# Stores issued from ScalarE's queue, loads alone on SyncE's, in a pairwise bilinear kernel

### Which function is being tuned?

```python
row_idx, col_idx = np.triu_indices(16, k=1)        # 120 pairs of fields
p = emb_inputs[:, row_idx]                         # (4096, 120, 256) float32
q = emb_inputs[:, col_idx]
out = jnp.einsum('bpe,pef->bpf', p, weight) * q + bias
```

### Which lines change?

ScalarE issues each unit's store, after a wait for its own bias addition; SyncE issues the loads in the same order as before, held back only by the raw weight slots. `LOAD_LEAD` goes.

```diff
-LOAD_LEAD = 9
...
             load(due for due in LOADS if due[0] <= 1)
             sp.dma_start(bias_sb[:], bias).then_inc(bias_loaded, 16)
-            load(due for due in LOADS if 1 < due[0] < LOAD_LEAD)
-
-            for u, (n, halves, rows) in enumerate(UNITS):
-                load(due for due in LOADS if due[0] == n + LOAD_LEAD)
-                sp.wait_ge(biased, u + 1)
-                sp.dma_start(out[OUT_INDEX[n], :, halves, rows], result[:, u % RESULT_SLOTS, halves, rows]).then_inc(
-                    stored[u % RESULT_SLOTS], 16)
+            load(due for due in LOADS if due[0] > 1)
...
                 added.then_inc(biased, 1)
+                act.wait_ge(biased, u + 1)
+                act.dma_start(out[OUT_INDEX[n], :, halves, rows], result[:, u % RESULT_SLOTS, halves, rows]).then_inc(
+                    stored[u % RESULT_SLOTS], 16)
```

### What did one profiled run look like?

How to read it: one execution, slowest core, us unless ns; L and a number is a source line. 1 busy time by engine, 2 the same in 40 slices (tenths; PEclk the granted TensorE clock), 3 DMA queues, 4 the chain that set the end, 5 groups by cost and what they waited for, 6 DMA issues and landing times.

```text
span 344.9 us, 4718 instructions; the slowest of 8 cores (342.6 to 344.9 us)
## 1 busy us (share of the span) xinstructions
PE 333.3 (97%) x1453; PEld 273.3 (79%) x1453; DVE 218.4 (63%) x217; ACT 161.6 (47%) x242; POOL 150.4 (44%) x66
## 2 busy tenths in 40 slices
PE   3999999999999999999999999999999999999993
PEld 1778888888888888888888888888888888888883
DVE  1998565554555555576557658557576676777783
ACT  0055644455444444536455444555444555444453
POOL 0725543525344353435525444454435535454420
PEclk9699999999999999999999999999999999999998
DMA  6999999999999999999999888886988888887536
GB/s 134 334 304 304 315 311 323 342 343 315 303 338 333 309 331 337 327 323 344 340 334 370 309 308 296 295 312 248 315 280 288 286 308 291 280 284 267 204 140 244
DMA packets 29113, 103.20 MB, mean 299 GB/s; under 512 B 3232, under 2 KB 3872, under 8 KB 29088
## 3 DMA queue, kind: packets, MB, share of 16 engines
q1 hardware_dynamic: 29088, 102.90, 90.7%
HBM read 39.97 MB, written 62.91 MB: 298 GB/s over the span
## 4 chain that ended last, share of the span: by engine, by line
PE 93%; DMA 2%; DVE 2%; issue 1%; ACT 1%; ACTq 0%; SPq 0%; DVEq 0%
PE xw L248 93%; DMA w_raw<-weight 2%; DVE product L216 1%; ACT result L294 1%; DVE x_hi L189 1%; ACTq L94 0%; SPq L159 0%; DVE w_hi L181 0%; DVEq L215 0%; ACTq L292 0%; DVE x_lo L195 0%; DVEq L211 0%; ACTq L290 0%; DVEq L194 0%; DVEq L178 0%
## 5 line engine op out<-in xcount | busy, mean ns | idle before, releaser
L294 ACT ACTIVATE result<-product,bias_sb 128x512 f32<-128x512 f32 (+1 forms) x241 | 160.3, 714 | 160.3 <-DVE product L216 130.2
L232 POOL TENSOR_TENSOR w_lo<-w_raw,w_hi 128x1024 fp32r<-128x1024 f32 (+2 forms) x62 | 150.2, 2423 | 180.1 <-DVE w_hi L181 180.1
L216 DVE TENSOR_TENSOR product<-xw,x_raw 128x1024 f32<-128x1024 f32 (+1 forms) x122 | 147.0, 1206 | 111.9 <-ACT result L294 81.1
L248 PE MATMUL xw<-x_hi,w_hi 128*128 128x512 f32 (+1 forms) x482 | 187.8, 390 | 4.1 <-DVE w_hi L181 4.1
L248 PE MATMUL xw<-x_hi,w_lo 128*128 128x512 f32 (+1 forms) x482 | 188.1, 391 | 0.0
L248 PE MATMUL xw<-x_lo,w_hi 128*128 128x512 f32 (+1 forms) x482 | 187.8, 390 | 0.0
L248 PEld LDWEIGHTS xw<-x_hi,w_hi 128*128 128x128 f32 x482 | 91.0, 189 | 23.7 <-issue 5.0
L248 PEld LDWEIGHTS xw<-x_hi,w_lo 128*128 128x128 f32 x482 | 91.0, 189 | 19.8 <-issue 1.1
L248 PEld LDWEIGHTS xw<-x_lo,w_hi 128*128 128x128 f32 x482 | 91.2, 189 | 19.1
L181 DVE CAST w_hi<-w_raw 128x1024 fp32r<-128x1024 f32 (+2 forms) x62 | 42.0, 679 | 1.5 <-DMA w_raw<-weight 1.5
L195 DVE TENSOR_TENSOR x_lo<-x_raw,x_hi 128x1024 fp32r<-128x1024 f32 (+1 forms) x16 | 20.5, 1280 | 1.4 <-DVE x_hi L189 0.5
## 6 DMA issues: line engine op xcount, KB each, us to landing
out<-result SPq DMA_DIRECT2D x119, 512.0 KB, 9.0
w_raw<-weight SPq DMA_DIRECT2D x59, 512.0 KB, 10.2
x_raw<-x SPq DMA_DIRECT2D x15, 512.0 KB, 12.7
x_raw<-x SPq DMA_DIRECT2D x2, 256.0 KB, 6.5
w_raw<-weight SPq DMA_DIRECT2D x2, 128.0 KB, 7.2
w_raw<-weight SPq DMA_DIRECT2D x1, 256.0 KB, 7.4
out<-result SPq DMA_DIRECT2D x1, 256.0 KB, 3.7
out<-result SPq DMA_DIRECT2D x2, 128.0 KB, 2.6
```

The source lines that it names most:

```text
L216: nc.vector.tensor_tensor(product[:, u % PRODUCT_SLOTS, halves, rows], xw[:, u % PSUM_SLOTS, halves, rows], x_raw[:, j, halves, rows], ALU ...
L232: nc.gpsimd.tensor_tensor(w_lo[:, split, k], w_raw[:, raw, k], w_hi[:, split, k].bitcast(F32), ALU.subtract).then_inc(w_split, 1)
L248: done = nc.tensor.matmul(xw[:, u % PSUM_SLOTS, half, rows], w[:, n % WEIGHT_SLOTS, k, f], xs[:, row, k, rows], start=start and t == 0, st ...
L294: added = nc.scalar.activation(result[:, u % RESULT_SLOTS, half, rows], product[:, u % PRODUCT_SLOTS, half, rows], ACT_IDENTITY, bias=bias ...
```

### How long did it take before?

| what | value |
|---|---|
| device time, median of 3 runs | 347.13 us (346.05 to 369.83) |
| span of the profiled execution, slowest core | 344.9 us (cores 342.6 to 344.9) |
| TensorE busy | 333.3 us (97%) |
| VectorE busy | 218.4 us (63%) |
| ScalarE busy | 161.6 us (47%) |
| GpSimd busy | 150.4 us (44%) |
| moved by DMA | 103.20 MB, mean 299 GB/s |
| store of 512 KB, issue to landing | 9.0 us median, x119 |
| weight load of 512 KB, issue to landing | 10.2 us median, x59 |
| field load of 512 KB, issue to landing | 12.7 us median, x15 |

### What was expected?

The prediction took TensorE to bound the kernel wherever the change acts, with nothing added in the steady stage. Three store issues at the end add 1.0 us: 347.1 + 1.0 = 348.1 us, between 345.0 and 352.0 us.

### Faster or slower?

New time over old: 1.0037, so close to no change.

The kernel after took 347.64 us (median of 20 runs, 346.7 to 371.45) against 346.88 us for the one before (20 runs): ratio 1.0037, 95% interval 1.0024 to 1.0051. It is slower by about a third of a per cent, some 1.0 to 1.3 us.

The account below looks back on a forecast made before the run.

Parts of the forecast that it names:

- TensorE bounds the kernel: Wherever the change acts: TensorE is busy throughout from 100 to 150 and 200 to 250 us, 2.70 us per pair.
- the 1.67 us and some tenths per pair on ScalarE: Steady stage: two bias additions (1.34 us) plus the store issue, and ScalarE's wait on its own result, against 2.70 us.
- nothing at all reaches TensorE: Steady stage: ScalarE's added store issues were to cost TensorE no time.
- three store issues of 0.33 us between the last additions: End of the kernel: three store issues stand between ScalarE's last five additions, 1.0 us more.
- the last issue and its landing follow either way: End of the kernel: the last store's issue and landing come after the additions before and after the change, adding nothing.
- loads come one or two pairs earlier: Steady stage: SyncE no longer holds loads behind a store; nothing waits for them there, worth about nothing.
- The way to a clearly slower time: First 150 us, DMA at its limit: loads take the stores' share, 358 us; slower by over 2% given 0.09.
- the 30 us more: First 150 us: ScalarE's 30.0 us wait for stores to free result slots doubles, in the slower case.
- 19 us of slack: In the slower case: some seven pairs of slack in PSUM and product slots, 7 x 2.7 us, leaving 11 us on TensorE.

### Why was the prediction right: the end cost what it said, by two terms that were both off?

The time forecast was 348.1 us, 1.0 us above the kernel before, called unchanged within 2%; measured were 347.64 us and +0.37%. The main cause is the end of the span. There the bias additions and the store issues of the last units now stand in one line on ScalarE, and from TensorE's last matmul to the end it takes 6.18 us for 5.27 (means of the cores), 0.9 us more. Moving only the last four stores to ScalarE and nothing else made the kernel 1.0024 times as long (1.0003 to 1.0045), with the mean core 0.84 and the shortest 0.96 us later.

*That TensorE bounds the kernel, and that the 1.67 us and some tenths per pair on ScalarE do not reach it.* Right as to ScalarE's turn: with 118 of the stores left on ScalarE, only the last four back on SyncE and the loads held to their old lead, the kernel took 0.9983 of the time before and TensorE 330.2 us on all eight cores. That nothing at all reaches TensorE held on half of the cores: after the change four needed 330.2 us from the first to the last pair, as all did before, and four 330.6 to 333.9.

*That three store issues of 0.33 us between the last additions make 1.0 us, and that the last issue and its landing follow either way.* The sum came out, but by luck: both terms were mis-sized, and their errors cancel. A store between two additions costs 0.57 us of idle time, of which the issue is 0.34, and the overlap of 0.10 us that additions in a row had; three of them made the stretch to the last addition 2.05 us longer, not 1.0. The last issue and its landing did not follow either way: on SyncE the last issue came 0.66 us behind the last addition (mean of the cores), queued behind the earlier issues, on ScalarE 0.08, and it landed 2.05 us after its issue for 2.60. From the last addition to the end 1.15 us came back, where the prediction had nothing. 2.05 - 1.15 = 0.9.

*That loads come one or two pairs earlier and that this is worth about nothing.* They came at most 2.0 us earlier in the mean of the cores, less than the 2.70 us of a pair (3.9 us on any core). That it is worth nothing isn't settled. With the last four stores back on SyncE and the loads still running ahead the kernel took 1.0031 of the time before (1.0007 to 1.0054); with the lead restored as well it took 0.9983 (0.9969 to 0.9997), but on another chip, against the kernel before on it.

*The way to a clearly slower time: the loads' own queue takes the stores' share, ScalarE's wait for result slots doubles, and the 30 us more, less 19 us of slack, cost 11 us.* The wait did more than double on the profiled cores, 30.0 to 68.1 us, and the stores did land later, but at the worst core TensorE lost 3.7 us, and on half of the cores nothing. ScalarE is idle for part of every pair anyway: its wait for products fell by 36.9 us while its wait for slots grew by 38.1, so adding the whole extra wait was wrong. What costs is a round of the slots that takes longer than TensorE's pace, by more than the slack in between takes up. On the worst core a round of six slots took 18.0 to 18.3 us where TensorE needs 6 x 2.70 = 16.2; with the last four stores and the lead put back a slot was held for 17.1 us in the mean between 75 and 125 us, and no core's TensorE lost time. It lasts as long as DMA is full, which is up to about 200 us and not 150: on that core the busy share of the DMA engines was 1.00 from 150 to 200 us and 0.89 from 200 to 250, where TensorE was gapless again. With two more slots, and the last four stores back on SyncE, no core's TensorE lost time.

Open: the whole change costs less than its two parts measured alone (1.0024 for the last four stores and 1.0031 for all the rest, against 1.0037 and 1.0029 for the whole in two comparisons), and the kernel before with only its last four stores moved has such stalls too (up to 1.1 us), so the middle's share in the 1.3 us is not settled. In the second comparison the change delayed the slowest core by 0.86 us, no more than the end explains.

### What carries over to other kernels?

Count the end of the kernel by itself: when an engine issues its own stores, each of them opens a gap between the last pieces that is longer than the issue, and ends their overlap, while a store on another queue costs its turn behind the ones before it; give the last few stores to the engine that is free there. Where DMA is full, compare slots times the pace per unit with a store's whole round, writing and landing; here a slot's hold went from 15.3 to 17.9 us between 75 and 125 us, and six slots cover 16.2. Of an engine's waits only the part counts that goes beyond the time it would have been idle. And before a wait in one trace is called the change's doing, look at a second execution.

### What did the runs show of the hardware?

- A store issued by ScalarE directly behind its addition opens a gap of 0.57 us, of which the issue is 0.34; without the store, the next addition starts 0.10 us before the one ahead of it ends.
- An issue on SyncE takes 0.33 us in the median, but among the last four stores of the kernel before the longest took 0.56 to 1.21 us, core by core; on ScalarE none of the 122 took over 0.38.
- With loads and stores in two queues the DMA share stayed where it was (1.02 for 1.04 between 100 and 150 us), and time moved from one to the other: of the transfers issued from 75 to 100 us, weight loads landed in 10.6 us for 13.5 and stores in 17.0 for 13.4 (means of the cores; 14.8 in another execution with the same middle as before).
- More result slots made the stores land later: 19.0 us for 17.1 with eight slots for six, loads ahead and the last four stores on SyncE in both.
- The same kernel before differed between two chips by 0.8 us on the slowest core (346.06 and 345.29), nearly as much as the change's main effect.
